# VectorE adds three pieces of squares ahead of TensorE; ranks written in order, a shorter inverse deviation, later row weights

## Chip, cores and metric

One Trainium2 chip, all 8 cores, each running the same program on its own eighth of the work. The metric is the device time of the slowest core in microseconds (us); the median of three runs is compared. TensorE is called PE, VectorE DVE, ScalarE ACT, GpSimd POOL and SyncE SP.

## The reference, cut to what matters

A block with a layer norm, a linear-decay attention with an RMS norm and an output product, and a mixture of 8 experts with a shared expert, for 8 sequences of 1024 tokens by 256 features:

```python
xn = _layernorm(x)
logits = xf @ w_gate.T
scores = softmax(logits)
s = (scores + expert_bias)          # 4 groups of 2 experts
top_groups = top_k(max-2 sums of the groups, 2)
topk_idx = top_k(s with the other groups masked, 2)
counts = bincount(topk_idx)
routed_in = xf[flat_idx] * weights
h = silu(grouped_mm(routed_in, w1, counts)) * grouped_mm(routed_in, w3, counts)
out = shared.at[flat_idx].add(grouped_mm(h, w2, counts))
x = x + attention(xn) + ffn(xn)
```

The flat list of (token, expert) pairs is cut into experts by the counts alone, and the scatter adds every pair's row to the output row whose number is the expert's. So each core writes its own 1024 tokens, and beside them one routed row, for which the routing of all 8192 tokens has to be known on every core.

## The kernel before

All tokens are held feature by feature (`xt`, two halves of 128 features, 8192 tokens). Routing works on them in seven pieces of 1024 tokens (`PIECES`; the core's own 1024 come from `xnt`). For a piece j, ACT squares it (`squares(j)`, L355) into `sq` or `sq_b`, and PE multiplies both the piece (`route_x(j)`) and its squares (`route_squares(j)`) by small weights (both L880), so that one PSUM bank `l_bank` collects, for each token, eight logits, the mean and the mean square. Each of `route_x` and `route_squares` is two halves of features by four groups of columns, eight products of 128x256.

The tokens are cut into two batches: batch 0 is chunks 0 and 1 (own tokens and pieces 1 to 3), batch 1 chunks 2 and 3 (pieces 4 to 7). A batch's bank is copied by ACT (`copy_logits`, L367), transposed by PE (`route_transposes`, L918) and then worked through on DVE, in one hand-written order:

- `route_stats(b)`: variance, then its inverse square root by a guess on the bits and three Newton steps of three operations (L591, L593, L595); `route_scale(b)` (L604) scales the logits and lets ACT take the exponential (`router_exp(b)`, L372).
- `route_scores(b)` (L611 to L616), `route_groups(b)` (L625 to L647) and `route_ranks(b)` (L667 to L694): sums, group ranks and expert ranks by comparisons, in bf16. Three operations write their result with steps: L637 (group ranks), L684 and L689 (expert ranks).
- `own_part(b)` and `route_rows(b)` (L699 to L711): the rank of the core's own expert, the place of each pair (`place`), and the weight of each pair's row; `row_parts(b)` splits the weight in two (L715, L717).

Between the two batches stand `gate_mul(i, m)` (L507), products for the shared expert. After both, DVE waits for the counts of all experts (L822, L824) and then builds a chunk's selection weights (`weights(q)`, L803 to L814), which PE transposes (`weight_transposes(q)`, L1078) and uses in `gather` (L1094) and `reduce` (L1109).

PE's order is written by hand too. After the routing products come the last parts of the shared expert's first product (`up_part`, L868), then L1016, and the own tokens' output: `o_part(0)`, `d_part(0)`, `o_part(1)`, `d_part(1)` and so on (L925), each of eight records. `o_part` writes one bank, `o_bank`; `o_part(1)` waits until ACT has drained `o_part(0)` (`o_drained`, L423).

ACT's order around that place is: two `silu` (L360), `row_act` and `row_up` (L414, L415), `router_exp(1)` with a table load ahead of it (L372), and only then `drain_o(0)` (L423):

```python
            router_exp(1)
            ...
            act.wait_ge(rms_ready, 1)
            drain_o(0)
```

SP's queue loads the pieces first; the expert weights w1 and w3 follow when the last piece has landed, and w2 goes into `sq` once five `route_squares` are done.

Of the kernel before, what the change touches and what calls it, by code (L numbers as in the profile page):

```python
# [7 lines left out]
KC = DIM // P  # L8
# [29 lines left out]
RSQRT_GUESS = 1597463007.0  # L38


# [4 lines left out]
OWN_TILES = NT * TT  # L45
# [3 lines left out]
def build(nc, x_t, x_own, x_row, small, w_up, w_down, w_o, w1, w2, w3, identity, consts, out_own, out_row):  # L49
# [13 lines left out]
    with ctx:  # L63
# [3 lines left out]
        def sem(name):  # L67
            return ctx.enter_context(nc.semaphore(name))
# [159 lines left out]
        o_added, y_ready = sem("o_added"), sem("y_ready")  # L228
        sq_ready = sem("sq_ready")
        x_routed, sq_routed = sem("x_routed"), sem("sq_routed")  # L230
# [104 lines left out]
        def _(act):  # L335
# [33 lines left out]
            def router_exp(b):  # L369
                act.wait_ge(scaled, b + 1)  # L370
                at = slice(CT * BATCHES[b][0], CT * BATCHES[b][1])
                A.activation(prob[:, at, :], prob[:, at, :], ACT.Exp).then_inc(exp_ready, 1)  # L372

# [98 lines left out]
        def _(dve):  # L472
# [95 lines left out]
            def route_stats(b):  # L568

                stat = lt[b].rearrange("p (t r) -> p t r", r=SLOT)[:, :, 0:STAT * (tiles_of(b) // CT)]  # L570
                stat = stat.rearrange("p t (a r) -> p a t r", r=STAT)
                mean, square, raw = stat[:, :, :, EO], stat[:, :, :, EO + 1], stat[:, :, :, 0:E]
                x, nx, y, t = of(b, var), of(b, half_var), of(b, tok_rstd), of(b, newton_t)
                dve.wait_ge(lt_ready, b + 1)
                mark(b, V.tensor_copy(by_chunk(b, newton_t), mean))
                after(b)
                mark(b, V.scalar_tensor_tensor(x, t, -1.0, t, ALU.mult, ALU.mult))
                after(b)
                mark(b, V.scalar_tensor_tensor(by_chunk(b, var), by_chunk(b, var), LN_EPS, square, ALU.add, ALU.add))
# [3 lines left out]
                mark(b, V.tensor_scalar(nx, x, -0.5, None, ALU.mult))  # L583
                after(b, 2)
                V.tensor_tensor(of(b, prob).rearrange("p (a t) e -> p a t e", t=CT), stat[:, :, :, 0:EO],
                                by_chunk(b, top).unsqueeze(3).to_broadcast([P, tiles_of(b) // CT, CT, EO]),
                                ALU.subtract).then_inc(lt_read, 1)
                after(b)

                for _ in range(3):  # L590
                    mark(b, V.tensor_tensor(t, y, y, ALU.mult))  # L591
                    after(b)
                    mark(b, V.tensor_tensor(t, t, nx, ALU.mult))  # L593
                    after(b)
                    mark(b, V.scalar_tensor_tensor(y, t, 1.5, y, ALU.add, ALU.mult))  # L595
                    after(b)
                if b == 0:
                    mark(b, V.memset(tok_rstd[:, 0:OWN_TILES], 1.0))
                    after(b)
# [19 lines left out]
            def route_groups(b):  # L619
# [16 lines left out]
                mark(b, V.tensor_tensor(rk[:, :, 2:4], far[:, 0], far[:, 1], ALU.add))  # L636
                mark(b, V.scalar_tensor_tensor(rk[:, :, 0:2].rearrange("p t i -> p i t"), far[:, :, :, 0], -1.0,  # L637
                                               far[:, :, :, 1], ALU.mult, ALU.subtract))
                after(b)
# [10 lines left out]
            def route_ranks(b):  # L650
# [50 lines left out]

            def route_rows(b):
# [4 lines left out]
                V.tensor_tensor(of(b, place), of(b, pos), of(b, own_rank), ALU.add).then_inc(row_ready, 1)  # L707
                chosen = of(b, prob)[:, :, E]
# [69 lines left out]
            route_scale(0)  # L778
            read_mean_squares()
            gate_mul(0, 1)  # L780
            route_scores(0)
            route_groups(0)
            route_ranks(0)
            own_part(0)
            route_rows(0)
            row_parts(0)
# [7 lines left out]
            own_part(1)  # L794
            route_rows(1)
            row_parts(1)

# [27 lines left out]
            dve.wait_ge(ends_sb, 1)  # L825
            dve.wait_ge(row_ready, 2 * NB)
# [26 lines left out]
        def _(pe):  # L853
# [54 lines left out]
            def route_squares(j, stop=False):  # L908

                a, h = j // 2, j % 2  # L910
                pe.wait_ge(sq_ready, j)
                route_products(a, [wsq[:, :]] * KC, [sq_of[a][:, k, :] for k in range(KC)], slice(h, h + 1),
                               stop=stop).then_inc(sq_routed, 1)
# [79 lines left out]
            route_x(4, start=True)  # L993
            route_squares(4)
            pe.wait_ge(silu_ready, 1)
            up_part(1, 0, 0)
            route_x(5)
            route_squares(5)
            route_x(6)
            pe.wait_ge(h_ready, 1)  # L1000
            up_part(1, 0, 1)
            route_squares(6)
            route_x(7)
            route_squares(7, stop=True)
            pe.wait_ge(silu_ready, 2)
            up_part(1, 1, 0, [0])
            route_transposes(1)
            up_part(1, 1, 0, [1])
            up_part(1, 1, 1)
# [214 lines left out]
```

## Time and profile before

| what | us |
|---|---|
| median of 3 runs (lowest to highest) | 78.15 (78.11 to 78.59) |
| the profiled execution's own time | 78.31 |
| span of the profiled core (core 3, the slowest) | 76.5 |
| spans of all cores | 75.4 to 76.5 |
| busy: PE, DVE, ACT, POOL | 71.2, 59.2, 47.6, 9.7 |

The span runs from the first to the last instruction of a core; the execution's time is 1.8 us longer. A row of the timeline gives the start within the span, the duration, engine, line, operation, output and input tiles, and in brackets how long the engine sat idle before it and what released it. Matmul records count two for a float32 product.

### The profile page before, as it was taken

The numbers are of one execution on the slowest core, as the hardware profiler recorded it, in microseconds if no ns is written. First come the engines' busy times: TensorE is split into PE (matmuls) and PEld (weight loads), VectorE is DVE, ScalarE is ACT, GpSimd is POOL, SyncE is SP. The second block draws the span as 40 slices with busy tenths as digits, with TensorE's granted clock in tenths as the row PEclk, the third lists the DMA queues.
The fourth block names the chain that finished last, engine by engine and source line by source line (L and its number), as shares of the span: only waits on it lengthen the run. The fifth ranks groups of instructions, "written<-read, shape, count | busy, mean of one in ns | idle before, by whom it ended". The sixth has DMA issues, their size and how long they took to land.

```text
span 76.5 us, 1901 instructions; the slowest of 8 cores (75.4 to 76.5 us)
## 1 busy us (share of the span) xinstructions
PE 71.2 (93%) x744; PEld 46.1 (60%) x744; DVE 59.2 (77%) x197; ACT 47.6 (62%) x69; POOL 9.7 (13%) x30
## 2 busy tenths in 40 slices
PE   3999896999999999999999999999799999999970
PEld 3999742636553453534453887358486777767750
DVE  2076767899999588699999999999989998982210
ACT  0296655399992959949493759835546644769200
POOL 6017227400000003500000200000700000000000
PEclk9999999999999999999999999999999999999999
DMA  1899999999999899830999894000000024032100
GB/s 13 248 195 276 319 305 276 306 353 351 381 304 347 308 317 349 291 116 11 302 246 296 233 385 173 17 0 0 0 9 4 0 102 172 0 137 107 39 9 1
DMA packets 4681, 13.96 MB, mean 182 GB/s; under 512 B 568, under 2 KB 832, under 8 KB 4544
## 3 DMA queue, kind: packets, MB, share of 16 engines
q1 hardware_dynamic: 4216, 13.63, 55.9%
q10 hardware_dynamic: 456, 0.21, 1.3%
q8 instruction: 6, 0.10, 0.6%
q14 instruction: 3, 0.02, 0.1%
HBM read 12.79 MB, written 1.05 MB: 181 GB/s over the span
## 4 chain that ended last, share of the span: by engine, by line
PE 75%; DMA 10%; POOL 3%; ACT 3%; DVE 2%; SPq 2%; issue 1%; POOLq 0%; DVEq 0%
PE pair L925 18%; PE pair L880 17%; PE pair L868 16%; DMA own<-x_own 10%; PE pair L1109 6%; PE pair L1094 4%; PE pair L1078 3%; PE pair L1036 2%; PE pair L1059 2%; PE pair L948 2%; ACT xn L383 1%; PE pair L859 1%; PE pair L889 1%; PE pair L918 1%; SPq L261 1%
## 5 line engine op out<-in xcount | busy, mean ns | idle before, releaser
L868 PE MATMUL pair<-xnt,wup 128*128 128x512 f32 x32 | 15.9, 611 | 0.0
L469 ACT ACTIVATE xt<-pair 128x1024 f32<-128x1024 f32 (+1 forms) x9 | 8.1, 929 | 3.9 <-PE pair L1094 3.9
L948 PE MATMUL pair<-ones 128*128 128x128 f32 x48 | 8.5, 335 | 1.3 <-DVE ones_b L722 1.3
L948 PEld LDWEIGHTS pair<-ones 128*128 128x128 f32 x48 | 7.6, 243 | 1.5 <-DVE ones_b L722 1.3
L355 ACT ACTIVATE sq_b<-xt 128x2048 f32<-128x2048 f32 x4 | 7.6, 1908 | 1.1 <-DMA xt<-x_t 1.0
L925 PE MATMUL pair<-wdn,xn 128*128 128x256 f32 x32 | 8.1, 392 | 0.0
L925 PE MATMUL pair<-wo,e_sb 128*128 128x256 f32 x32 | 8.0, 389 | 0.0
L868 PEld LDWEIGHTS pair<-xnt,wup 128*128 128x128 f32 x32 | 5.3, 190 | 4.6 <-issue 4.3
L880 PE MATMUL pair<-xt,wgx 128*32 128x256 f32 x112 | 7.4, 382 | 0.0
L925 PEld LDWEIGHTS pair<-wdn,xn 128*128 128x128 f32 x32 | 5.7, 189 | 1.7 <-issue 0.8
L925 PEld LDWEIGHTS pair<-wo,e_sb 128*128 128x128 f32 x32 | 5.7, 190 | 1.1 <-ACT xt L423 0.2
L355 ACT ACTIVATE sq<-xt 128x2048 f32<-128x2048 f32 x3 | 5.7, 1909 | 0.8 <-DMA xt<-x_t 0.8
L486 DVE BATCH_NORM_STATS2 stats<-own 128x6 f32<-128x256 f32 x8 | 3.0, 418 | 3.7 <-DMA own<-x_own 3.7
L880 PEld LDWEIGHTS pair<-xt,wgx 128*32 128x32 f32 x112 | 3.3, 109 | 3.4 <-issue 1.5
L1109 PE MATMUL pair<-xt,ws 128*32 128x128 f32 x128 | 4.9, 278 | 0.0
L383 ACT ACTIVATE xn<-own,shift,rstd 128x256 f32<-128x256 f32 x5 | 2.9, 597 | 2.9 <-POOL shift L305 2.9
L880 PE MATMUL pair<-sq_b,wsq 128*32 128x256 f32 x64 | 4.2, 380 | 0.0
L1094 PE MATMUL pair<-a_blk,ws_tr_sb 64*128 64x256 f32 x32 | 3.7, 322 | 0.0
L1109 PEld LDWEIGHTS pair<-xt,ws 128*32 128x32 f32 x128 | 3.1, 109 | 1.1 <-issue 0.3
L859 PE MATMUL pair<-ident,xn 128*128 128x128 f32 x16 | 2.5, 281 | 1.2 <-ACT xn L383 1.2
L317 POOL TENSOR_TENSOR rms<-rms,power 128x8 f32<-128x8 f32 x1 | 1.6, 1633 | 15.7 <-DVE rms L543 15.7
L428 ACT ACTIVATE xt<-pair 128x512 f32<-128x512 f32 x3 | 1.8, 598 | 2.9 <-PE pair L925 2.9
(182 smaller groups left out, 127.6 us busy)
## 6 DMA issues: line engine op xcount, KB each, us to landing
xt<-x_t SPq DMA_DIRECT2D x7, 1024.0 KB, 17.7
xt<-w SPq DMA_DIRECT2D x4, 512.0 KB, 8.2
own<-x_own SPq DMA_DIRECT2D x4, 256.0 KB, 5.8
sq<-w SPq DMA_DIRECT2D x1, 1024.0 KB, 12.7
out_own<-own SPq DMA_DIRECT2D x4, 256.0 KB
wup<-w_up SPq DMA_DIRECT2D x1, 512.0 KB, 7.6
wdn<-w_down SPq DMA_DIRECT2D x1, 256.0 KB, 21.4
wo<-w_o SPq DMA_DIRECT2D x1, 256.0 KB, 18.8
```

What stands on the lines that cost most here:

```text
L355: A.activation(sq_of[a][:, :, h * HALF:h * HALF + HALF], xt[:, :, HALF * j:HALF * j + HALF], ACT.Square).then_inc(sq_ready, 1)
L383: A.activation(xn[:, n, :], own[:, n, :], ACT.Identity, bias=shift[:, n:n + 1], scale=rstd[:, n:n + 1]).then_inc(xn_ready[i], 1)
L469: A.activation(s_rows[:, n % ROW_BUFS, part], z[n % 2][:, part], ACT.Silu).then_inc(row_act_ready, 1)
L486: V.bn_stats(stats[:, t, :], own[:, t, :]).then_inc(stat_step, 1)
L859: last = T.transpose(tp[i // 2][k][:, (at + t) * P:(at + t + 1) * P], xn[:, OT * i + t, k * P:(k + 1) * P], ident)
L868: last = T.matmul(up[i][2 * m + n], wup[:, k, cols], xnt[:, i, k, :], start=(k == 0), stop=(k == KC - 1))
L880: last = T.matmul(to[:, halves, :], w[:, SLOT * slot:SLOT * slot + SLOT], groups[:, c, halves, :], start=(start and j == 0), stop=(stop an ...
L925: last = T.matmul(bank_of[:, t * DIM:(t + 1) * DIM], rows_of(t, k), w[:, k, :], start=(k == 0), stop=(k == KC - 1))
L948: T.matmul(bank[6][:, 0:P], ones[:, :], ones[:, :], start=True, stop=True)
L1078: last = T.transpose(p_wst[:, j * P:(j + 1) * P], ws[:, t:t + 4, :].rearrange("p t r -> p (t r)"), ident)
L1094: last = T.matmul(z[n % 2][:, u * TILE + j * DIM:u * TILE + (j + 1) * DIM], ws_t[q][rows_u, at * P:(at + 1) * P], a_blk[rows_u, :, :].rear ...
L1109: last = T.matmul(p_acc[SLOT * c:SLOT * c + SLOT, :], ws[:, 8 * n + j, :], s_rows[:, n % ROW_BUFS, at * HID:(at + 1) * HID], start=(n == 0 ...
```

## The change

Four things are changed; nothing else moves.

1. For pieces 4, 5 and 6, DVE adds the two halves of features of the squares (`sum_squares(j)`, 128x1024 float32, in place), and PE then multiplies one half, four products in place of eight. PE's order is written anew so that each of these stands later. On DVE the three sums stand ahead of `route_scores(0)`, behind it, and ahead of `route_groups(0)`, and `gate_mul(0, 1)` comes behind `route_scores(0)`.
2. The inverse deviation takes seven operations in place of nine: a polynomial step of four and one Newton step of three. Its result is off by a constant factor, which the exponential's scale takes back.
3. The three operations with stepped writes (now L653, L700, L705) write in order and read with steps.
4. `route_rows(b)` is cut in two. Batch 1's row weights and their split (four operations) come behind `weights(0)` and `weights(1)`.

```diff
+SUMMED = (4, 5, 6)
+            def sum_squares(j):
+                dve.wait_ge(sq_ready, j)
+                at = slice(HALF * (j % 2), HALF * (j % 2) + HALF)
+                s = sq_of[j // 2]
+                V.tensor_tensor(s[:, 0, at], s[:, 0, at], s[:, 1, at], ALU.add).then_inc(sq_added, 1)
...
-                for _ in range(3):
-                    mark(b, V.tensor_tensor(t, y, y, ALU.mult))
-                    mark(b, V.tensor_tensor(t, t, nx, ALU.mult))
-                    mark(b, V.scalar_tensor_tensor(y, t, 1.5, y, ALU.add, ALU.mult))
+                mark(b, V.tensor_tensor(t, y, y, ALU.mult))
+                mark(b, V.tensor_tensor(t, t, x, ALU.mult))
+                mark(b, V.scalar_tensor_tensor(t, t, -10.0 / 3.0, t, ALU.add, ALU.mult))
+                mark(b, V.scalar_tensor_tensor(y, t, 5.0, y, ALU.add, ALU.mult))
+                mark(b, V.tensor_tensor(t, y, y, ALU.mult))
+                mark(b, V.tensor_tensor(t, t, nx, ALU.mult))
+                mark(b, V.scalar_tensor_tensor(y, t, 1.5, y, ALU.add, ALU.mult))
...
-                mark(b, V.scalar_tensor_tensor(r[:, :, 0:4].rearrange("p t i -> p i t"), by_j[:, :, :, 0], -1.0,
-                                               by_j[:, :, :, 1], ALU.mult, ALU.subtract))
+                mark(b, V.scalar_tensor_tensor(r[:, :, 0:4], by_j[:, :, :, 0].rearrange("p i t -> p t i"), -1.0,
+                                               by_j[:, :, :, 1].rearrange("p i t -> p t i"), ALU.mult, ALU.subtract))
...
-                low = r_pairs[:, :, 0, :].rearrange("p x i -> p i x")
-                mark(b, V.tensor_tensor(low, low, pairs_j, ALU.subtract))
+                low = r_pairs[:, :, 0, :]
+                mark(b, V.tensor_tensor(low, low, pairs_j.rearrange("p i x -> p x i"), ALU.subtract))
...
             weights(0)
             weights(1)
+            route_rows(1)
+            row_parts(1)
+            dve.wait_ge(row_ready, 2 * NB)
...
+                halves = range(KC)
+                if j in SUMMED:
+                    pe.wait_ge(sq_added, SUMMED.index(j) + 1)
+                    halves = range(1)
```

DVE before, from the scaled logits of batch 0 (L604) to its group sums (L625); L507 is `gate_mul(0, 1)`, L611 to L616 the scores:

```order
L604 TENSOR_TENSOR prob<-prob,tok_rstd 128x288
L543 TENSOR_SCALAR rms<-pair 128x8
L507 TENSOR_TENSOR xn<-xn,pair 128x512
L611 TENSOR_REDUCE total<-prob 128x32
L613 TENSOR_TENSOR score<-total,par 128x256
L616 TENSOR_TENSOR score<-score,prob 128x256
L625 TENSOR_TENSOR gscore<-score 128x128
```

The same stretch now (L620 is the scaling, L553 a sum of squares, L627 to L632 the scores, L641 the group sums):

```order
L620 TENSOR_TENSOR prob<-prob,tok_rstd 128x288
L545 TENSOR_SCALAR rms<-pair 128x8
L553 TENSOR_TENSOR sq<-sq 128x1024
L627 TENSOR_REDUCE total<-prob 128x32
L629 TENSOR_TENSOR score<-total,par 128x256
L632 TENSOR_TENSOR score<-score,prob 128x256
L553 TENSOR_TENSOR sq<-sq 128x1024
L509 TENSOR_TENSOR xn<-xn,pair 128x512
L553 TENSOR_TENSOR sq_b<-sq_b 128x1024
L641 TENSOR_TENSOR gscore<-score 128x128
```

One sum takes the place of `gate_mul(0, 1)` ahead of the scores; two sums and `gate_mul(0, 1)` now stand between the scores and the group sums.

PE before, from the products of piece 4 to the second half of batch 1's transposes (L880 with `xt` is `route_x`, with `sq` or `sq_b` is `route_squares`, L868 is `up_part`, L918 the transposes):

```order
L880 MATMUL pair<-xt,wgx 32x256 x8
L880 MATMUL pair<-sq,wsq 32x256 x8
L868 MATMUL pair<-xnt,wup 128x512 x2
L880 MATMUL pair<-xt,wgx 32x256 x8
L880 MATMUL pair<-sq,wsq 32x256 x8
L880 MATMUL pair<-xt,wgx 32x256 x8
L868 MATMUL pair<-xnt,wup 128x512 x2
L880 MATMUL pair<-sq_b,wsq 32x256 x8
L880 MATMUL pair<-xt,wgx 32x256 x8
L880 MATMUL pair<-sq_b,wsq 32x256 x8
L868 MATMUL pair<-xnt,wup 128x512
L918 MATMUL pair<-ident,l_sb 128x128 x4
```

The same stretch now (L905, L893 and L948 in place of L880, L868 and L918):

```order
L905 MATMUL pair<-xt,wgx 32x256 x8
L893 MATMUL pair<-xnt,wup 128x512 x2
L905 MATMUL pair<-xt,wgx 32x256 x8
L893 MATMUL pair<-xnt,wup 128x512 x2
L905 MATMUL pair<-sq,wsq 32x256 x4
L905 MATMUL pair<-xt,wgx 32x256 x8
L905 MATMUL pair<-sq,wsq 32x256 x4
L905 MATMUL pair<-xt,wgx 32x256 x8
L893 MATMUL pair<-xnt,wup 128x512
L905 MATMUL pair<-sq_b,wsq 32x256 x12
L893 MATMUL pair<-xnt,wup 128x512
L948 MATMUL pair<-ident,l_sb 128x128 x4
```

Three groups of eight products of squares are four each, and stand one or more groups later; the last x12 is four for piece 6 and eight for piece 7.

## Rows read from the trace of the kernel before

**Rows 1.** The page, chain that ended last, shares of the span by engine.

```profile
PE 75%; DMA 10%; POOL 3%; ACT 3%; DVE 2%; SPq 2%; issue 1%; POOLq 0%; DVEq 0%
```

**Rows 2.** Timeline, 42 to 47 us, where batch 1's exponential holds ACT (core 3).

```profile
42.45 0.18 DVE L591 TENSOR_TENSOR newton_t<-tok_rstd 128x32 f32<-128x32 f32 x1
...
44.74 0.46 DVE L604 TENSOR_TENSOR prob<-prob,tok_rstd 128x288 f32<-128x288 f32 x1
...
44.77 1.99 PE L925 MATMUL pair<-wdn,xn 128*128 128x256 f32 x8
45.12 1.28 DVE L507 TENSOR_TENSOR xn<-xn,pair 128x512 f32<-128x512 f32 x2
45.23 0.44 ACT L372 ACTIVATE prob<-prob 128x288 f32<-128x288 f32 x1 [0.93 <-DVE prob L604]
45.70 0.84 ACT L423 ACTIVATE xt<-pair,rms 128x256 f32<-128x256 f32 x2
...
46.60 1.99 PE L925 MATMUL pair<-wo,e_sb 128*128 128x256 f32 x8
```

**Rows 3.** Timeline of DVE, 29 to 33 us, around batch 0's scores.

```profile
29.79 0.68 DVE L507 TENSOR_TENSOR xn<-xn,pair 128x512 f32<-128x512 f32 x1
31.25 0.42 DVE L611 TENSOR_REDUCE total<-prob 128x32 f32<-128x256 f32 x1 [0.79 <-ACT prob L372]
...
32.62 0.30 DVE L625 TENSOR_TENSOR gscore<-score 128x128 f32<-128x128 f32 x1
```

**Rows 4.** Timeline of ACT, 30 to 33 us, batch 0's exponential.

```profile
30.78 0.44 ACT L372 ACTIVATE prob<-prob 128x288 f32<-128x288 f32 x1
31.12 1.90 ACT L355 ACTIVATE sq_b<-xt 128x2048 f32<-128x2048 f32 x1
```

**Rows 5.** Timeline of DVE, 22 to 24 us, an addition of 128x1024 and its follower.

```profile
22.31 1.23 DVE L539 TENSOR_TENSOR xt<-xt 128x1024 f32<-128x1024 f32 x1
23.45 0.17 DVE L766 COPY row_t<-pair 128x16 f32<-128x16 f32 x1
```

**Rows 6.** DVE groups by line and shape, 25 to 60 us: busy, mean ns.

```profile
L684 DVE SCALAR_TENSOR_TENSOR rank<-xt 128x128 bf16<-128x128 bf16 x2 | 1.5, 732 | 0.0
L689 DVE TENSOR_TENSOR rank<-rank,xt 128x128 bf16<-128x128 bf16 x2 | 0.9, 444 | 0.0
L625 DVE TENSOR_TENSOR gscore<-score 128x128 f32<-128x128 f32 x2 | 0.6, 296 | 0.1
L637 DVE SCALAR_TENSOR_TENSOR grank<-xt 128x64 bf16<-128x64 bf16 x2 | 0.6, 292 | 0.0
L709 DVE SCALAR_TENSOR_TENSOR row_w<-own_rank,cst,prob 128x32 f32<-128x32 f32 x2 | 0.5, 268 | 0.0
L711 DVE TENSOR_TENSOR row_w<-row_w,total 128x32 f32<-128x32 f32 x2 | 0.4, 194 | 0.1
```

**Rows 7.** Chain that ended last, in order of time: start, us, what.

```profile
26.58 1.86 PE pair L880 x32
...
58.01 0.65 PE pair L1078 x4
...
61.25 0.44 PE pair L1078 x4
```

**Rows 8.** Timeline of DVE, at 61.7 us.

```profile
61.73 0.69 DVE L819 CAST ws_tr_sb<-pair 128x512 fp32r<-128x512 f32 x1
```

**Rows 9.** Core 0: PE's last products, and the granted clock (third from the end).

```profile
71.83 1.07 PE L1059 MATMUL pair<-sq 128*1 128x64 f32 x64
...
74.50:75.00 0.50, 0.00 (x0) 0.00 (x0) 0.00 (x0) 0.00 (x0) 0.00 (x0) 1.00 0.01 2
75.00:75.40 0.40, 0.00 (x0) 0.00 (x0) 0.00 (x0) 0.00 (x0) 0.00 (x0) 0.60 0.00 0
```

**Rows 10.** Core 3, first products (L948) by half microseconds: PE busy and records.

```profile
4.30:4.80 0.50, 0.50 (x4) 0.50 (x4) 1.00 0.95 215
...
5.30:5.80 0.50, 0.50 (x7) 0.50 (x7) 1.00 0.62 199
```

**Rows 11.** Core 1, timeline of ACT: batch 1's exponential.

```profile
44.56 0.44 ACT L372 ACTIVATE prob<-prob 128x288 f32<-128x288 f32 x1 [0.29 <-DVE prob L604]
```

More of the change, by code:

```diff
@@ L38 @@
 RSQRT_GUESS = 1597463007.0
+RSQRT_UNIT = 3.0 / 8.0
 C_HEADS, C_LIMIT, C_GLIMIT, C_OWN, C_OWN_LIMIT, C_POS, C_SEL, C_END = 0, 128, 136, 140, 148, 149, 213, 221
@@ L371, in router_exp @@
                 at = slice(CT * BATCHES[b][0], CT * BATCHES[b][1])
-                A.activation(prob[:, at, :], prob[:, at, :], ACT.Exp).then_inc(exp_ready, 1)
+                A.activation(prob[:, at, :], prob[:, at, :], ACT.Exp, scale=RSQRT_UNIT).then_inc(exp_ready, 1)
             act.wait_ge(small_in, 16)
@@ L588, in route_stats @@
                 after(b)
-                for _ in range(3):
-                    mark(b, V.tensor_tensor(t, y, y, ALU.mult))
-                    after(b)
-                    mark(b, V.tensor_tensor(t, t, nx, ALU.mult))
-                    after(b)
-                    mark(b, V.scalar_tensor_tensor(y, t, 1.5, y, ALU.add, ALU.mult))
-                    after(b)
+                mark(b, V.tensor_tensor(t, y, y, ALU.mult))
+                after(b)
+                mark(b, V.tensor_tensor(t, t, x, ALU.mult))
+                after(b)
+                mark(b, V.scalar_tensor_tensor(t, t, -10.0 / 3.0, t, ALU.add, ALU.mult))
+                after(b)
+                mark(b, V.scalar_tensor_tensor(y, t, 5.0, y, ALU.add, ALU.mult))
+                after(b)
+                mark(b, V.tensor_tensor(t, y, y, ALU.mult))
+                after(b)
+                mark(b, V.tensor_tensor(t, t, nx, ALU.mult))
+                after(b)
+                mark(b, V.scalar_tensor_tensor(y, t, 1.5, y, ALU.add, ALU.mult))
+                after(b)
                 if b == 0:
-                    mark(b, V.memset(tok_rstd[:, 0:OWN_TILES], 1.0))
+                    mark(b, V.memset(tok_rstd[:, 0:OWN_TILES], 1.0 / RSQRT_UNIT))
                     after(b)
@@ L636, in route_groups @@
                 mark(b, V.tensor_tensor(rk[:, :, 2:4], far[:, 0], far[:, 1], ALU.add))
-                mark(b, V.scalar_tensor_tensor(rk[:, :, 0:2].rearrange("p t i -> p i t"), far[:, :, :, 0], -1.0,
-                                               far[:, :, :, 1], ALU.mult, ALU.subtract))
+                mark(b, V.scalar_tensor_tensor(rk[:, :, 0:2], far[:, :, :, 0].rearrange("p i t -> p t i"), -1.0,
+                                               far[:, :, :, 1].rearrange("p i t -> p t i"), ALU.mult, ALU.subtract))
                 after(b)
@@ L707, in route_rows @@
                 V.tensor_tensor(of(b, place), of(b, pos), of(b, own_rank), ALU.add).then_inc(row_ready, 1)
+            def route_rows(b):
                 chosen = of(b, prob)[:, :, E]
@@ L779, in _ @@
             read_mean_squares()
+            sum_squares(4)
+            route_scores(0)
+            sum_squares(5)
             gate_mul(0, 1)
-            route_scores(0)
+            sum_squares(6)
             route_groups(0)
@@ L784, in _ @@
             own_part(0)
+            route_places(0)
             route_rows(0)
@@ L794, in _ @@
             own_part(1)
-            route_rows(1)
-            row_parts(1)
+            route_places(1)
             def weights(q):
@@ L910, in route_squares @@
                 a, h = j // 2, j % 2
-                pe.wait_ge(sq_ready, j)
-                route_products(a, [wsq[:, :]] * KC, [sq_of[a][:, k, :] for k in range(KC)], slice(h, h + 1),
+                halves = range(KC)
+                if j in SUMMED:
+                    pe.wait_ge(sq_added, SUMMED.index(j) + 1)
+                    halves = range(1)
+                else:
+                    pe.wait_ge(sq_ready, j)
+                route_products(a, [wsq[:, :] for _ in halves], [sq_of[a][:, k, :] for k in halves], slice(h, h + 1),
                                stop=stop).then_inc(sq_routed, 1)
@@ L997, in _ @@
             route_x(5)
-            route_squares(5)
-            route_x(6)
             pe.wait_ge(h_ready, 1)
             up_part(1, 0, 1)
-            route_squares(6)
+            route_squares(4)
+            route_x(6)
+            route_squares(5)
             route_x(7)
-            route_squares(7, stop=True)
             pe.wait_ge(silu_ready, 2)
             up_part(1, 1, 0, [0])
+            route_squares(6)
+            route_squares(7, stop=True)
+            up_part(1, 1, 0, [1])
             route_transposes(1)
-            up_part(1, 1, 0, [1])
             up_part(1, 1, 1)
```

9 lines of the change are left out of this document (4 added, 5 removed).

## The prediction

> **What bounds the kernel now.** I read the shares of the chain first: PE carries 75% of it [rows 1], so at first sight fewer products are time. Then I looked for places where PE only just gets what it needs, as a shorter PE is worth nothing behind such a place. The timeline between 42 and 47 us has one. PE's `d_part(0)` starts at 44.77 and `o_part(1)` follows at 46.60 without a gap, but `o_part(1)` needs `o_bank` emptied, and ACT's drain ends at 45.70 + 0.84 = 46.54, only 0.06 us earlier [rows 2]. ACT cannot drain sooner: its exponential of batch 1 stands ahead of the drain in its queue and begins at 45.23, after ACT has been idle 0.93 us for DVE's scaled logits (L604, 44.74) [rows 2]. So DVE's routing work up to L604 of batch 1, then exponential, then drain, ends together with PE's own work. Whatever DVE gains or loses before L604 moves `o_part(1)`; whatever PE saves before it turns into waiting.
>
> How far back that DVE chain reaches: at 31.25 DVE waits 0.79 us for batch 0's exponential [rows 3], which itself shows no wait for DVE when it starts at 30.78 [rows 4]. From 31.25 to 44.74 I see no wait on DVE. So what DVE does before 31.25 is covered as long as it fits, and all that it does from there to L604 counts.
>
> **The change part by part.**
>
> *Sums of squares, DVE.* The nearest row is an addition of the same shape and type, L539: 1.23 us, its follower starting 1.14 us after it [rows 5]. The first sum takes the place of `gate_mul(0, 1)`: before, 29.79 to 31.25 held 0.68 of work and 0.79 of waiting [rows 3], room of 1.46 for 1.23. It is free. If that cover went, it would cost up to 1.23. The second and third sum and the displaced `gate_mul(0, 1)` come behind 31.25: 2 x 1.14, and 1.28 / 2 = 0.64 for the product [rows 2, 5], together **+2.92**. Their inputs are there: the square of piece 6 is ACT's next operation after the exponential, done at 31.12 + 1.90 = 33.0 [rows 4], and the third sum begins at 32.62 + 1.14 + 0.64 = 34.4.
>
> *Inverse deviation.* Batch 0's two operations less lie before 31.25 and only lengthen the wait for the exponential: 0. Batch 1's count: nine take 44.74 - 42.45 = 2.29, so two are 0.51 [rows 2]: **-0.51**. The new operations are of the same kinds on the same 32 elements.
>
> *Ranks in order.* Before, the three stepped writes cost 732 + 444 + 292 = 1468 ns in a batch [rows 6]. An unstepped operation costs 194 ns at 32 elements and 296 at 128, so 160 plus 1.06 per element. If the new form is unstepped in price, it is 296 + 296 + 228 = 820: -0.65. But now the reads are stepped, and the one row with a far-stepped SBUF read, L709 (one input picked out of rows of nine floats), takes 268 where L711 takes 194: 2.3 ns more per element, 3.4 in all. At that price: 160 + 128 x 3.4 twice, and 160 + 64 x 3.4, 1.57 us: +0.1. L709 also reads a column of scalars, which may be part of its extra, so I take the rate half way, 2.2 ns: 442 + 442 + 301 = 1.19 us: **-0.28** for batch 0. Batch 1's lies behind L604 of batch 1.
>
> The Trainium skill, Advanced Engine Details and Errata, section Memory Cachelines, says that SBUF is accessed in lines of 16 bytes, that a line has to be hit at least twice running to hide the access, and that a stride which meets a new line each time pays. The steps of 128 bytes in the new reads do that. By that rule they could pay what the stepped writes pay now; that is a rival below, priced from rows.
>
> The sum at L604 of batch 1: 2.92 - 0.51 - 0.28 = **+2.13** us (1.8 to 2.5 with the two ends for the ranks; 2.85 with the rival's). ACT and the drain follow, and `o_part(1)` starts at 46.60 + 2.1 = 48.7.
>
> *Products saved, PE.* The 32 records at 26.58 are 16 products, one group of piece 4 and one of its squares: 1.86 us, 0.93 for a group of eight [rows 7]. Each of the three cuts halves a group, 0.465: -1.4, less what PE waits for the second sum, which ends at 32.62 + 1.23 = 33.85, about when PE comes to it; I allow 0.2. PE then is ready for `o_part(1)` at 46.60 - 1.2 = 45.4 and **waits until 48.7, some 3.3 us**. The saving is lost there.
>
> *Row weights of batch 1.* Moved from ahead of `weights(0)` to behind `weights(1)`, some 0.85 us (four operations of 182 to 268 ns, L709 and L711 among them [rows 6]). Before, the transposes at 58.01 take 0.65 where the same take 0.44 at 61.25 [rows 7]: 0.2 of waiting for `ws`. That goes: **-0.2**. What is late next: DVE's copy of the second transposes at 61.73, with PE's transposes ending at 61.69 [rows 7, 8]. DVE comes there with 2.13 and batch 1's -0.28, at 63.58; PE's transposes end at 61.69 + 2.13 - 0.2 = 63.62. Again level, so no more is won or lost. If reads are dearer, DVE is late here too. No DMA moves to another place in its queue; w2 waits for the fifth group of squares, which still comes before the landings of w1 and w3 end.
>
> *The clock.* In the trace of before PE is never idle for 3 us in mid-run. At the end it is: on core 0 its last products end at 71.83 + 1.07 = 72.9, and the granted clock, full until 75.0, is 0.60 on the average of 75.0 to 75.4 [rows 9], so it went from the higher level (2.4 GHz) to the lower (1.2) about 2.2 us after the last product. With a wait of 3.3 us the same can happen in mid-run. No row shows how long it stays low when PE works again. The nearest are core 3's first products: 4 records in half a microsecond before 5.3 us and 7 after [rows 10], so a slower pace for 4.0 us from the first product at 1.3, though the clock's column reads full there. If a low stretch in mid-run lasts as long, at half the clock it loses 2.0; at the pace of these rows (4 of 7) 1.7. Part of it would fall into the wait, and the core that loses its clock need not be the latest; I take **+1.1**, bounds 0 and 2.0.
>
> Sums: against the profiled 78.31, the wait alone gives 78.31 + 2.13 - 0.2 = 80.24, and with the clock 81.34. The median of the runs is 0.16 below the profiled execution, so **80.1** and **81.2**.
>
> **The rivals.**
>
> *The wait without the clock: 80.1* (79.7 to 80.5). For it: the fall at the end is seen on core 0 and the clock's mean on core 3 is full. Against: 3.3 us is longer than the 2.2 after which it fell. Chance 0.27.
>
> *Stepped reads as dear as stepped writes.* L684 costs 4.5 ns per element; at that price the three operations take 732 + 732 + 446 = 1910, +0.44 in a batch [rows 6]. `o_part(1)` comes at +2.85, and DVE, with another 0.44 in batch 1, is late for the counts by as much: +3.2 in all, 81.4 without the clock and 82.5 with it. For it: L709. Against: L709's own extra is half of that, and its column of scalars may be part of it. Chance 0.12.
>
> *No change to tell.* Transfers that land earlier than in this execution let the exponential of batch 0 start earlier, and with it DVE's chain. Core 1 shows such a state: its exponential of batch 1 begins at 44.56 after only 0.29 of waiting [rows 11], 0.7 earlier than on core 3. If the slowest core is such a one, +2.13 becomes 1.4, and with ranks at the cheap end 0.9: 78.9. Chance 0.10.
>
> *Faster.* The saved products carry to the end. That needs the drain to end by 45.4, so L604 of batch 1 1.1 us earlier than before, where I count 2.1 later: DVE would have to give back 3.3 us more than I see, by additions that cost far under the 1.23 of L539. The time would be 78.31 - 1.2 - 0.16 = 76.95 (PE's 1.2 is the most it can bring). For it: DVE's long 732 ns writes and the seven operations are real savings. Against: every row of that size takes 1.2. Chance 0.09.
>
> **How the numbers follow.** The forecast, wait and clock, has 0.42, its own range 80.6 to 82.2. A measurement here can tell about 1% (0.8 us) from no change. Slower by over 1%: 0.42 + 0.27 + 0.12 = 0.81; within 1%: 0.10; faster by over 1%: 0.09. The range goes from 78.8, which leaves out the faster case and the lower half of no change, to 82.6, the dearest reads with the clock.
>
> **What would show it.** Right: ACT idle ahead of batch 1's exponential for about 4 us, `o_part(1)` some 2 us later than 46.60, PE idle some 3 us before it, the three sums 1.2 us each, the granted clock below full in a stretch after the idle. The transposes of `ws` without a wait. Wrong: L604 of batch 1 not later than 45.5, or the wait made good after 50 us. The rank operations settle their own term: 300 ns, 450 or over 700.

## The result, and the profile after

The changed kernel takes 80.18 us (median of four executions, 80.02 to 80.54) where the kernel before takes 78.33 in the same runs (78.11 to 78.59): ratio 1.0248, 95% interval 1.0209 to 1.0287, so slower. The forecast was 81.2, its range 78.8 to 82.6; the likeliest case's own range, 80.6 to 82.2, was missed by 0.4. A repeat (below) gave 1.0255. Medians are over all executions, while the ratios leave out those in which one die's cores ran over 1% longer than the other's at a lower clock, or which took over 1.5% more than the kernel's fastest (two of the repeat's six), so a ratio need not be that of the two medians beside it.

The profiled execution took 80.25, its span is 78.5 on core 4, and core 3, whose rows stand ahead of the prediction, ends after 78.2. The page's shares of the chain that ended last have moved from PE to DVE and the loads, against [rows 1]:

```profile
PE 33%; DMA 25%; DVE 18%; SPq 7%; ACT 6%; issue 5%; POOL 1%; POOLq 0%; DVEq 0%; ACTq 0%
```

The timeline of core 3 answers to [rows 2 to 5] and [rows 7]. L553 is a sum of squares, L620 scales the logits, L374 is the exponential, L425 the drain and L955 `o_part` and `d_part`; L905 is a routing product, L836 the last write of `ws` for a chunk and L1108 the transposes of `ws`:

```profile
27.17 1.07 PE L905 MATMUL pair<-xt,wgx 128*32 128x256 f32 x16
...
30.00 1.22 DVE L553 TENSOR_TENSOR sq<-sq 128x1024 f32<-128x1024 f32 x1
30.95 0.45 ACT L374 ACTIVATE prob<-prob 128x288 f32<-128x288 f32 x1
31.43 0.42 DVE L627 TENSOR_REDUCE total<-prob 128x32 f32<-128x256 f32 x1 [0.21 <-ACT prob L374]
...
32.80 1.22 DVE L553 TENSOR_TENSOR sq<-sq 128x1024 f32<-128x1024 f32 x1
33.95 0.68 DVE L509 TENSOR_TENSOR xn<-xn,pair 128x512 f32<-128x512 f32 x1
34.54 1.22 DVE L553 TENSOR_TENSOR sq_b<-sq_b 128x1024 f32<-128x1024 f32 x1
35.68 0.28 DVE L641 TENSOR_TENSOR gscore<-score 128x128 f32<-128x128 f32 x1
...
44.47 1.99 PE L955 MATMUL pair<-wdn,xn 128*128 128x256 f32 x8
...
45.07 0.18 DVE L599 TENSOR_TENSOR newton_t<-tok_rstd 128x32 f32<-128x32 f32 x1
...
46.64 0.46 DVE L620 TENSOR_TENSOR prob<-prob,tok_rstd 128x288 f32<-128x288 f32 x1
...
47.13 0.45 ACT L374 ACTIVATE prob<-prob 128x288 f32<-128x288 f32 x1 [3.12 <-DVE prob L620]
47.60 0.84 ACT L425 ACTIVATE xt<-pair,rms 128x256 f32<-128x256 f32 x2
48.50 1.99 PE L955 MATMUL pair<-wo,e_sb 128*128 128x256 f32 x8 [2.04 <-ACT xt L425]
...
58.27 0.28 DVE L836 TENSOR_TENSOR ws<-hot,row_wl 128x128 f32<-128x128 f32 x1
...
59.77 0.60 PE L1108 MATMUL pair<-ident,ws 128*128 128x128 f32 x4
```

Read it from the bracket at 48.50 backwards. PE waits 2.04 us for the drain (L425); the drain follows the exponential in ACT's queue; and the exponential has waited 3.12 us for DVE's scaled logits. Before, the logits came at 44.74, now at 46.64. In the eight cores PE's wait at this place is 1.57 to 2.04 us. Between 32.80 and 35.68 stand the two sums and the product for the shared expert that DVE now does ahead of them: 2.88 us.

DVE's groups (core 4, 25 to 62 us), mean ns of one, answer to [rows 5, 6]; the last three are the operations that now write in order and read with steps:

```profile
L553 DVE TENSOR_TENSOR sq<-sq 128x1024 f32<-128x1024 f32 x2 | 2.4, 1220 | 0.0
...
L700 DVE SCALAR_TENSOR_TENSOR rank<-xt 128x128 bf16<-128x128 bf16 x2 | 0.8, 378 | 0.0
...
L705 DVE TENSOR_TENSOR rank<-rank,xt 128x128 bf16<-128x128 bf16 x2 | 0.6, 287 | 0.0
L653 DVE SCALAR_TENSOR_TENSOR grank<-xt 128x64 bf16<-128x64 bf16 x2 | 0.4, 222 | 0.0
```

On core 4 the clock also moved. The windows (start:end, length, then busy time of PE, PEld, DVE, ACT, POOL, and the granted clock third from the end), and below them core 4's timeline of PE (L1066 follows `o_part(1)`):

```profile
46.00:47.00 1.00, 0.00 (x0) 0.00 (x0) 1.00 (x2) 0.97 (x3) 0.00 (x0) 1.00 0.00 0
47.00:48.00 1.00, 0.66 (x3) 0.61 (x4) 0.93 (x4) 0.98 (x2) 0.00 (x0) 0.94 0.02 8
48.00:51.00 3.00, 3.00 (x11) 1.73 (x13) 2.83 (x12) 1.80 (x6) 0.00 (x0) 0.50 0.00 0
51.00:52.00 1.00, 1.00 (x12) 0.24 (x8) 1.00 (x4) 0.49 (x2) 0.00 (x0) 0.85 0.00 0
52.00:54.00 2.00, 2.00 (x14) 1.13 (x7) 1.93 (x10) 0.60 (x1) 0.00 (x0) 1.00 0.00 0
```

```profile
47.34 3.28 PE L955 MATMUL pair<-wo,e_sb 128*128 128x256 f32 x8 [2.02 <-ACT xt L425]
50.54 2.27 PE L1066 MATMUL pair<-xt,row_x 128*32 128x512 f32 x16
52.75 1.99 PE L955 MATMUL pair<-wdn,xn 128*128 128x256 f32 x8
```

The clock is full while PE idles. The 0.94 of 47 to 48 is 0.12 us at half, so it falls at about 47.9, when PE has been working again for half a microsecond; by the 0.85 of 51 to 52 it is full again from about 51.3. The other seven cores have 1.00 from 47 to 54. From 47.34 to 52.75 core 4 needs 5.41 us for what core 3 does in 3.77 (48.50 to 52.27), 1.64 more. But core 4 had come to this place 1.16 earlier than core 3, so it ends only 0.3 later.

### The profile page after: what moved, and what is told of

Its sections match the earlier page's. It is cut to its first block, busy times and chain, and to the rows that moved or that the text cites. A ratio compares the mean times of both kernels' runs of the same rounds, so it can differ in the third digit from the quotient of the medians.

```text
span 78.5 us, 1853 instructions; the slowest of 8 cores (76.7 to 78.5 us)
## 1 busy us (share of the span) xinstructions
PE 72.3 (92%) x720; PEld 47.0 (60%) x720; DVE 60.6 (77%) x196; ACT 47.4 (60%) x69; POOL 10.4 (13%) x30
## 2 busy tenths in 40 slices
DMA packets 4681, 13.96 MB, mean 178 GB/s; under 512 B 568, under 2 KB 832, under 8 KB 4544
## 4 chain that ended last, share of the span: by engine, by line
PE 33%; DMA 25%; DVE 18%; SPq 7%; ACT 6%; issue 5%; POOL 1%; POOLq 0%; DVEq 0%; ACTq 0%
DMA xt<-x_t 25%; PE pair L955 14%; PE pair L1139 6%; SPq L265 4%; PE pair L1124 4%; PE pair L1066 3%; PE pair L1108 2%; ACT sq L357 2%; PE pair L1089 2%; SPq L263 2%; PE pair L978 2%; DVE sq_b L553 1%; ACT xt L425 1%; ACT L374 1%; DVE xt L683 1%
## 5 line engine op out<-in xcount | busy, mean ns | idle before, releaser
L893 PE MATMUL pair<-xnt,wup 128*128 128x512 f32 x32 | 16.2, 614 | 0.0
L955 PE MATMUL pair<-wo,e_sb 128*128 128x256 f32 x32 | 9.3, 437 | 2.0 <-ACT xt L425 2.0
L978 PE MATMUL pair<-ones 128*128 128x128 f32 x48 | 9.4, 362 | 1.3 <-DVE ones_b L741 1.3
L978 PEld LDWEIGHTS pair<-ones 128*128 128x128 f32 x48 | 8.5, 269 | 1.5 <-DVE ones_b L741 1.3
L955 PEld LDWEIGHTS pair<-wo,e_sb 128*128 128x128 f32 x32 | 6.4, 212 | 3.6 <-ACT xt L425 2.4
L955 PE MATMUL pair<-wdn,xn 128*128 128x256 f32 x32 | 8.1, 393 | 0.0
L893 PEld LDWEIGHTS pair<-xnt,wup 128*128 128x128 f32 x32 | 5.2, 190 | 4.5 <-issue 4.2
L905 PE MATMUL pair<-xt,wgx 128*32 128x256 f32 x112 | 7.4, 382 | 0.0
L955 PEld LDWEIGHTS pair<-wdn,xn 128*128 128x128 f32 x32 | 5.7, 190 | 1.7 <-issue 0.8
L905 PEld LDWEIGHTS pair<-xt,wgx 128*32 128x32 f32 x112 | 3.3, 110 | 3.4 <-issue 1.5
L319 POOL TENSOR_TENSOR rms<-rms,power 128x8 f32<-128x8 f32 x1 | 2.5, 2542 | 15.2 <-DVE rms L545 15.2
L425 ACT ACTIVATE xt<-pair,rms 128x256 f32<-128x256 f32 x6 | 2.5, 470 | 2.0 <-PE pair L955 2.0
L905 PE MATMUL pair<-sq_b,wsq 128*32 128x256 f32 x56 | 3.6, 381 | 0.0
L304 POOL TENSOR_TENSOR rstd<-var_eps,power 128x2 f32<-128x2 f32 x4 | 2.9, 722 | 5.2 <-DVE neg_mean L494 5.2
```

What stands on the lines that cost most here:

```text
L304: G.tensor_tensor(rstd[:, at], var_eps[:, at], power[:, :].to_broadcast([P, OT]), ALU.pow)\
L425: A.activation(o_part_sb[:, n, :], o_bank[:, t * DIM:(t + 1) * DIM], ACT.Copy, scale=rms[:, at:at + 1])\
L893: last = T.matmul(up[i][2 * m + n], wup[:, k, cols], xnt[:, i, k, :], start=(k == 0), stop=(k == KC - 1))
L905: last = T.matmul(to[:, halves, :], w[:, SLOT * slot:SLOT * slot + SLOT], groups[:, c, halves, :], start=(start and j == 0), stop=(stop an ...
L955: last = T.matmul(bank_of[:, t * DIM:(t + 1) * DIM], rows_of(t, k), w[:, k, :], start=(k == 0), stop=(k == KC - 1))
L978: T.matmul(bank[6][:, 0:P], ones[:, :], ones[:, :], start=True, stop=True)
```

## The experiments

The theory: DVE's routing up to the scaled logits of batch 1 decides; the first sum lies in DVE's old wait and is free, the other two push the exponential, the drain and so `o_part(1)`. The rivals: another part of the change costs the time; or the clock does; or it is ACT's order, not DVE's work. Unless an edit is called one of the kernel before, it is one of the changed kernel. Ratios are to the kernel before in the same runs.

**No sums, the other three parts kept**

```diff
-SUMMED = (4, 5, 6)
+SUMMED = ()
```

(with DVE's and PE's order of the kernel before)

> The changed kernel without the three sums and with PE's and DVE's order of before around them; the seven operations, the ranks in order and the late row weights stay. Theory (the sums on DVE delay batch 1's scaled logits, and ACT's exponential and drain behind them): the logits come about 1.1 us earlier than before (0.5 from the operations, 0.6 from the ranks), the drain is off PE's way, PE runs through; only PE's own small waits go, so 0.3 to 0.6 us faster than before, ratio to before about 0.995. Rival (the late row weights or the new rank reads cost something later): not faster than before, ratio 1.00 to 1.01.

78.13 against 78.39: 0.9962 (0.9935 to 0.9988). The timeline of core 7, its slowest: the exponential has no bracket, so it no longer waits for DVE, and PE reaches `o_part(1)` without a wait.

```profile
43.05 0.46 DVE L620 TENSOR_TENSOR prob<-prob,tok_rstd 128x288 f32<-128x288 f32 x1
...
44.80 0.44 ACT L374 ACTIVATE prob<-prob 128x288 f32<-128x288 f32 x1
...
47.08 1.89 PE L952 MATMUL pair<-wo,e_sb 128*128 128x256 f32 x8
```

So the loss belongs to the sums, with the orders of DVE and PE that go with them; the rest of the change is a small gain. PE's order alone, which puts the transposes of batch 1 one product later, does not hold DVE up: in the changed kernel core 3's DVE shows no wait from 31.43 to its scaled logits.

**The sums alone**, in the kernel before with the new order of DVE and PE, old inverse deviation, ranks and row weights:

> The kernel before with the three sums, PE's new order and nothing else of the change. Theory: the logits of batch 1 come 2.9 us later, o_part(1) 2.8 us later, PE waits over 3 us ahead of it, ratio to before 1.035 to 1.04. Rival (the saved products of PE carry to the end and the other parts cost the time): 1.0 to 1.2 us faster than before, ratio 0.985.

82.82 against 78.39, ratio 1.0533 (1.0489 to 1.0577), more than expected. Core 7's timeline, from an execution of 81.69:

```profile
47.38 0.44 ACT L373 ACTIVATE prob<-prob 128x288 f32<-128x288 f32 x1 [4.12 <-DVE prob L612]
...
48.74 2.73 PE L941 MATMUL pair<-wo,e_sb 128*128 128x256 f32 x8 [3.03 <-ACT xt L424]
```

The wait is the predicted 3 us here, and the eight records take 2.73 in place of 1.99: in this execution four cores, core 7 among them, had a mean granted clock of 0.975 to 0.979. Parts 2 to 4 are thus worth some 2.2 us in the presence of the sums (1.0533 less 1.0248), though 0.3 without them.

**The wait filled with products.** Two kernels keep PE busy with products of constants into a bank that nobody reads there: eight in the changed kernel, twelve in the sums alone.

```diff
             d_part(0)
+            pe.wait_ge(silu_ready, 4)
+            keep_clock(8)
             o_part(1)
```

> The changed kernel with eight products of ones by ones (128x128) on PE between d_part(0) and o_part(1), which fill most of its wait of 2 us and change no result. Theory (the wait of 2 us is the cost; the clock is lost on one to three of eight cores in some executions, and seldom on the one that ends last): all granted clocks stay at 1.00, and the time falls by 0 to 0.4 us against the changed kernel, ratio to before 1.02 to 1.025. Rival (the clock carries a good part, as the forecast's 1.1 us had it): 1 us or more faster than the changed kernel, ratio 1.012 or less.

79.58 against 78.35: 1.0162 (1.0130 to 1.0193), between the theory (1.02 to 1.025) and the rival (1.012 or less). PE's timeline on core 4, the products and then `o_part(1)` at its old pace of 1.99 with 0.52 of wait left:

```profile
45.69 1.95 PE L978 MATMUL pair<-ones 128*128 128x128 f32 x16
...
48.16 1.99 PE L955 MATMUL pair<-wo,e_sb 128*128 128x256 f32 x8 [0.52 <-ACT xt L425]
```

> The kernel with the sums alone and twelve such products in the wait ahead of o_part(1), which is 3.0 us there. Theory: most clocks of that kernel's executions were below 1 (0.975 to 0.979, some 0.958), because its wait is longer; with them kept, the time falls from 82.8 to 81.0 to 81.4, ratio to before 1.033 to 1.04, and that is the wait itself. Rival (the extra over the 2.9 us of the wait comes from something else in the sums): stays at 82.4 or more, ratio 1.05.

80.89: 1.0347 (1.0312 to 1.0382). So of the 1.0533 of the sums alone some 1.5 us is the clock and 2.7 the wait; in the changed kernel the same difference is 0.0086 or 0.7 us, with an error of 0.4, for the clock, and 1.3 for the wait. Parts 2 to 4 thus take about half of the wait away, 1.4 us.

**The changed kernel again**, unedited, with the clocks of every execution:

> The changed kernel itself, unedited, to see what the clock costs in it execution by execution: which cores' mean granted clock falls to 0.978 is recorded for each. Theory (the loss of clock on a core adds about 0.7 us to the slowest core): executions with no core at 0.978 take 79.4 to 80.0, as the kernel with products in the wait did (1.0162), and those with one or more take 80.1 to 81.0. Rival (the loss is covered, as the two executions with full clocks at 80.02 and 80.54 beside two without at 80.11 and 80.25 say): both kinds agree within 0.2 us, and the products in the wait gain by something else.

| executions (us) | no core under 0.997 | one or more cores at 0.975 to 0.979 |
|---|---|---|
| of the result | 80.02, 80.54 | 80.25, 80.11 |
| of the repeat (before: 78.25) | 79.69, 79.76 | 80.34, 80.87, 81.06, 81.21 |

The repeat speaks for the theory: 79.7 with full clocks, 80.3 and above without. The first four executions do not: 80.54 came with full clocks. Over the eight that enter the two ratios the means are 80.00 and 80.39, so the clock is worth 0.4 where it falls (0.6 with 81.06 and 81.21, which enter no ratio), 0.9 by the repeat alone, and it fell in half of these eight. Why 80.54 came about is open. In the repeat's profiled execution (81.21) the five cores that lost their clock had waited 2.28 to 2.31 us at `o_part(1)`, the three that kept it 1.79 to 2.11.

**The drain first.** ACT drains `o_part(0)` and copies two small tiles ahead of the exponential of batch 1, so that PE no longer hangs on DVE at `o_part(1)`; the small `silu` that loads the next table moves behind the exponential with it:

```diff
-            router_exp(1)
             ...
             drain_o(0)
             ...
             A.activation(row_rms[:, :], p_ms_row, ACT.Copy).then_inc(row_ht_ready, 1)
+            router_exp(1)
```

> The changed kernel with ACT's drain of o_part(0) and the two small copies behind it put ahead of batch 1's exponential. Theory: PE's wait of 2 us ahead of o_part(1) goes, but DVE's chain to the picked experts is as late as it was, so PE waits at the counts instead, 1.5 us or so; 0.3 to 0.8 us faster than the changed kernel, ratio to before about 1.015 to 1.02. Rival (ACT's order alone is the cause): all of the 2 us comes back, ratio to before 1.00 or less.

79.75 against 78.39: 1.0167 (1.0127 to 1.0206). Core 0, the slowest of an execution of 80.88; L709 is in this kernel the choice of experts (`picked`), which the counts need:

```profile
46.37 0.44 ACT L374 ACTIVATE prob<-prob 128x288 f32<-128x288 f32 x1 [1.00 <-DVE prob L619]
...
55.11 0.40 PE L1078 MATMUL pair<-picked,ones_b 128*128 128x128 bf16 x4 [2.02 <-DVE picked L709]
```

The wait at `o_part(1)` is gone and comes back at the counts, 2.02 us here and 1.56 to 1.59 on the other seven cores, where `o_part(1)` had 1.57 to 2.04. DVE's own length is the bound; the drain is only the first place where PE meets it.

**One sum, two sums, and both with the drain first.** One sum: piece 4 alone, behind `gate_mul(0, 1)` and ahead of the scores; two: pieces 4 and 5, the second behind the scores. In both, `gate_mul(0, 1)` is back ahead of the scores, and PE's order is that of the kernel before but for the squares of the summed pieces, which stand later.

```diff
-SUMMED = (4, 5, 6)
+SUMMED = (4,)
+            gate_mul(0, 1)
             sum_squares(4)
             route_scores(0)
-            sum_squares(5)
-            gate_mul(0, 1)
-            sum_squares(6)
```

> The changed kernel with the sum for piece 4 only, behind gate_mul(0, 1) and ahead of batch 0's scores, pieces 5 and 6 as before. Theory: this sum fits into the wait for batch 0's exponential (late by 0.3 us at most), the logits of batch 1 still come 0.7 us earlier than before, so PE's saved half group (0.46 us) counts in full: 0.7 to 1.1 us faster than before, ratio 0.987 to 0.992, and 0.4 us below the kernel without sums. Rival (products saved in routing never reach the end): the same as the kernel without sums.

77.73 against 78.39: 0.9917 (0.9882 to 0.9952), under both kernels, though under the one without sums by only 0.35 us, with an error as large. In core 6's timeline batch 1's exponential and `o_part(1)` have no wait, and the sum stands ahead of the scores (L627):

```profile
30.19 0.45 ACT L374 ACTIVATE prob<-prob 128x288 f32<-128x288 f32 x1
30.24 1.22 DVE L553 TENSOR_TENSOR sq<-sq 128x1024 f32<-128x1024 f32 x1
...
31.38 0.41 DVE L627 TENSOR_REDUCE total<-prob 128x32 f32<-128x256 f32 x1
...
43.72 0.46 DVE L620 TENSOR_TENSOR prob<-prob,tok_rstd 128x288 f32<-128x288 f32 x1
...
44.21 0.44 ACT L374 ACTIVATE prob<-prob 128x288 f32<-128x288 f32 x1
...
46.47 1.89 PE L953 MATMUL pair<-wo,e_sb 128*128 128x256 f32 x8
```

This sum does not lie wholly in DVE's old wait. Batch 0's exponential ends at 30.19 + 0.45 = 30.64, and the scores start 0.74 us behind it (0.23 to 0.75 on the eight cores), where they follow within 0.03 when DVE waits for it [rows 3, 4]. So on core 6 some 0.7 us of the sum is paid on DVE's chain. It costs nothing at the end because parts 2 and 3 take more out of that chain (0.57 and 0.58 us, worked out below): the drain ends at 44.68 + 0.84 = 45.52, 0.95 us ahead of `o_part(1)`.

> As the kernel with one sum, with the sum for piece 5 too, behind batch 0's scores, and ACT's drain ahead of batch 1's exponential. Theory: the second sum adds 1.1 us to DVE's chain; the drain no longer hangs on it, but the picked experts do, which had 1.3 us to spare with one sum; PE gains 0.46 and then waits 0.3 at the counts: within 0.3 us of the kernel with one sum, ratio to before 0.988 to 0.995. Rival (what counts is PE's work, DVE has room): 0.4 us faster than with one sum, ratio 0.986. Rival (the drain ahead of the exponential delays something else): slower than with one sum, ratio 0.997 or more.

78.59 against 78.35: 1.0027 (0.9999 to 1.0056), some 0.85 us over one sum and against my theory of that moment. Two things differed, so the two runs that follow take one each.

> Sums of pieces 4 and 5, ACT's order as in the changed kernel. Theory (DVE's chain to the scaled logits of batch 1 decides): with one sum they came at 43.72; the second sum stands behind the room ahead of the scores and adds 1.22, so 44.94, against 44.74 in the kernel before. o_part(1) then starts at 46.8 and PE's saving of 0.9 is lost in a wait of about 1 us there: within 0.4 us of the kernel before, ratio 1.000 to 1.006, and about the same as two sums with the drain first (1.0027). Rival (the order of ACT cost that time, not the second sum): near the kernel with one sum, ratio 0.990 to 0.995, with little wait at o_part(1).

78.59 against 78.26: 1.0038 (1.0014 to 1.0062), as the theory had it; the wait at `o_part(1)` is 0.60 where it expected about 1. Core 2, its slowest:

```profile
45.60 0.44 ACT L374 ACTIVATE prob<-prob 128x288 f32<-128x288 f32 x1 [1.69 <-DVE prob L620]
...
46.96 1.99 PE L954 MATMUL pair<-wo,e_sb 128*128 128x256 f32 x8 [0.60 <-ACT xt L425]
```

> One sum (piece 4) with ACT's drain ahead of the exponential of batch 1. Theory (one sum leaves no wait at o_part(1), so there is nothing for an earlier drain to win; the exponential comes about 0.5 later and DVE with it): within 0.3 us of one sum alone (0.9917), ratio 0.990 to 0.996. Rival (the drain first delays DVE, and DVE is what the end waits for): 0.8 us more than one sum alone, ratio 1.000 to 1.004, with a wait of 0.5 to 1 us at the counts and behind them.

78.68 against 78.26: 1.0053 (1.0035 to 1.0071). Here the rival held. Core 4, its slowest (L423 is the drain, L626 the first operation of the scores, L709 as above):

```profile
44.38 0.84 ACT L423 ACTIVATE xt<-pair,rms 128x256 f32<-128x256 f32 x2 [1.39 <-PE pair L952]
...
46.71 0.44 ACT L374 ACTIVATE prob<-prob 128x288 f32<-128x288 f32 x1
47.18 0.42 DVE L626 TENSOR_REDUCE total<-prob 128x32 f32<-128x256 f32 x1 [1.70 <-ACT prob L374]
...
54.87 0.40 PE L1076 MATMUL pair<-picked,ones_b 128*128 128x128 bf16 x4 [0.45 <-DVE picked L709]
```

With the drain first ACT has to wait for PE's `o_part(0)`, 1.39 us, before it can do the exponential and the table load ahead of it; the exponential comes at 46.71 where one sum alone has it at 44.21 (core 6). DVE then waits 1.70 for it, and PE for DVE at the counts. The order costs about 1.1 us where DVE is not late. With two sums it takes away PE's 0.60 at `o_part(1)` and gives DVE a wait of 0.80, in the run with both changes, core 7:

```profile
46.87 0.42 DVE L626 TENSOR_REDUCE total<-prob 128x32 f32<-128x256 f32 x1 [0.80 <-ACT prob L374]
```

so the two orders come out alike there (1.0027 and 1.0038).

**Row weights back ahead of the counts** (part 4 undone):

```diff
+            route_rows(1)
+            row_parts(1)
             ...
             weights(0)
             weights(1)
-            route_rows(1)
-            row_parts(1)
```

> The changed kernel with batch 1's row weights and their split back ahead of the counts and the first chunks' weights. Theory: on the changed kernel PE comes to the transposes of the selection weights 1.2 us after they are ready, so 0.86 us more ahead of them stays hidden: the same time as the changed kernel within 0.2 us, ratio to before 1.02 to 1.028. Rival (the late row weights save the 0.2 us that PE waited there, as the forecast put it, or more): 0.3 to 0.9 us slower than the changed kernel, ratio 1.03.

Ratio 1.0241 (1.0189 to 1.0294), where the changed kernel has 1.0248: no difference beyond an error of 0.5 us. As the clock makes these executions uneven, I tried it once more with the eight products:

> Batch 1's row weights back ahead of the counts, with the eight products in the wait so that the clock stays out of the comparison with that kernel (1.0162). Theory (in the changed kernel DVE comes to the counts ahead of PE by more than these four operations take, so their place is worth nothing): ratio 1.013 to 1.019. Rival (their place is worth the predicted 0.2 us or more): 1.019 to 1.024, with a wait of PE at the counts or at the first selection weights.

79.69 against 78.25: 1.0204 (1.0168 to 1.0239), against 1.0162 (1.0130 to 1.0193) with the weights late. The intervals overlap and the value lies on the rival's side, but the wait that the rival wants is on none of the eight cores. Core 3, its slowest, with `ws` written at 59.18 and its transposes without a bracket:

```profile
58.90 0.28 DVE L838 TENSOR_TENSOR ws<-hot,row_wl 128x128 f32<-128x128 f32 x1
...
59.53 0.60 PE L1109 MATMUL pair<-ident,ws 128*128 128x128 f32 x4
```

By the two comparisons part 4 is worth -0.05 us with an error of 0.5, and 0.33 with an error of 0.4: its worth is not settled.

## Why the prediction came out as it did

**The place and the mechanism** were right: DVE's chain to L604 of batch 1, then exponential, drain, `o_part(1)`. The number of sums shows it best: none 0.9962, one 0.9917, two 1.0038, three 1.0248. One sum is carried by what parts 2 and 3 give back, each further one is paid, and with three the displaced `gate_mul(0, 1)` as well.

**The sum at the scaled logits.** Forecast +2.13, measured +1.73: from the exponential of batch 0 to the logits of batch 1 there are 46.64 - 30.95 = 15.69 us, before 44.74 - 30.78 = 13.96 [rows 2, 4]. By terms:

- The first sum free: right. On core 3 it fills 30.00 to 31.22 in the old room and leaves 0.21 of the 0.79 of wait [rows 3]; on six of the eight cores no wait is left, but the scores start at most 0.15 behind the exponential. The room is there because `gate_mul(0, 1)` has left it, and that is paid in the next term.
- Two sums and the product +2.92: 2.88.
- Inverse deviation -0.51: seven operations take 46.64 - 45.07 = 1.57 where nine took 2.29, so -0.72. Of this 0.27 is one operation of before that took 0.46 where its like take 0.18 or 0.19 (the third row below); after, a row weight (L730) is long instead, 0.34 in place of 0.19. Together that is -0.57.
- Ranks -0.28: **mis-sized**, 378 + 287 + 222 = 887 ns where 1468 stood [rows 6], so -0.58 (batch 0 on core 3: 0.39, 0.28 and 0.22 us). I had taken a rate half way between unstepped and L709. Two of the three pay nothing for the steps (287 at 128 elements, 222 at 64; the unstepped L641 takes 290 at 128), and L700 about 0.09. So the extra of L709 does not carry over to these reads. The dear rival asked for 732, 732 and 446 ns and falls. The Trainium skill, Advanced Engine Details and Errata, section Memory Cachelines, has a penalty where each access meets a new line of 16 bytes. The steps here are of 128 bytes; beyond the 0.09 of L700 the trace shows no such penalty.

Together, 2.88 - 0.57 - 0.58 makes the measured +1.73. Three rows of the timeline of the kernel before, core 3, that were not shown ahead and are used here, in the next paragraph and in the last section:

```profile
26.51 1.07 PE L880 MATMUL pair<-xt,wgx 128*32 128x256 f32 x16
...
43.08 0.45 POOL L319 TENSOR_TENSOR row_h<-row_act,row_up 64x128 f32<-64x128 f32 x1 [11.50 <-ACT row_up L415]
43.12 0.46 DVE L591 TENSOR_TENSOR newton_t<-tok_rstd 128x32 f32<-128x32 f32 x1
```

**PE's arrival.** Forecast 45.4 and a wait of 3.3; measured 46.46 (44.47 + 1.99) and 2.04. The saving itself was 0.96 us, not 1.2: from the batch's first routing products to `d_part(0)` there are 44.47 - 27.17 = 17.30, before 44.77 - 26.51 = 18.26 [rows 2]. Of the rest, 0.66 is that PE came to this stretch later in this execution, and 0.16 that the arrival is taken here as start plus duration, which before gives 46.76 and not 46.60. That it would lose all of its saving here was right.

**Row weights -0.2.** From `o_part(1)` to the end core 3 needs 29.7 us, 29.9 before, and the transposes of `ws` have no wait, with 1.2 us to spare (58.55 against 59.77). The saving is there, but the move isn't shown to be its cause: with the weights back in their place the spare is still 0.35. The cheaper ranks of batch 1, counted in the forecast only at the later copy, are enough for it (0.58).

**The wait alone** was forecast at +1.93. The trace of core 3 gives 1.73 - 0.2 = 1.53, the kernel with products 1.3, the four executions with full clocks 80.00 against 78.3, 1.7. The forecast read core 3 and took it for all, and core 3 was the tightest: before, its drain ended 0.06 us ahead of `o_part(1)` [rows 2], on the other seven cores 0.28 to 0.96 ahead, so that there the first part of the delay was covered. Between the two profiled executions core 3's span grew by 1.7 us, those of the six others that kept their clock by 0.8 to 1.5.

**The clock +1.1** was the step that failed in size. The fall in mid-run did happen, and a core that loses its clock loses 1.64, near the 1.7 to 2.0 of the bound. But it hit only some cores, in half the compared executions, and in the profiled one a core that had been early. In the median it is worth some 0.15 to 0.55: measured +1.85 in all, less the 1.3 to 1.7 of the wait (0.7 by the ratio of the kernel with products). So the time came out at 80.18, where the rival without the clock stood (80.1), but not for that rival's reason: both terms were there, each smaller than forecast. That the whole range held the time is owed to its reaching down over the rivals; the likeliest case's sum was 1.0 too high.

**Not faster**, since DVE had 1.46 us of room, and 1.15 more from parts 2 and 3, and was given three times 1.22 and the displaced product. The third rival, cores with more room than core 3, was there in part, as the slacks of 0.28 to 0.96 show; its time of 78.9 was reached in none of the ten executions of the changed kernel, of which the fastest took 79.69.

## What to carry to other kernels

Before moving work from the busiest engine to another, look for the first place where the busy engine already waits for that other one, or would with a few tenths less: behind it the saving is worth nothing, and what the helper gains in work is paid in full. Give the helper what it has to spare at that place, and no more: here one sum (0.9917), which lay partly in a wait of its own and partly in what two other parts of the change had saved. Read the slack on every core, as the slowest core of one execution can be the tightest one. A queue that is put in another order to hide such a wait (the drain first) can move the wait on to the next place, and costs where there was nothing to hide.

## What the runs showed of the hardware that was not expected

- bf16 operands read by VectorE with steps of 128 bytes cost almost nothing (287 ns at 128 elements, 222 at 64, 378 for the form with a scalar), where the same operations with writes in steps of 8, 8 and 16 bytes took 444, 292 and 732 [rows 6].
- After an idle stretch of about 2 us in mid-run TensorE's granted clock fell to half on some cores and not on others: in the profiled execution on core 4 after 2.02 us, not on core 7 after 2.02 or core 3 after 2.04. On core 4 it fell only when the engine had been at work again for 0.5 us, and stayed low until about 51.3 while PE was busy. Eight products of constants in the gap kept it full in 11 executions of 12.
- One operation in DVE's chain takes 0.14 to 0.29 us longer than its like, and it was another one in the changed kernel (on core 3 L730) than before (L591). On all eight cores, before and after, it is the operation that begins while POOL does its one product `row_h` (0.45 us; 43.08 to 43.53 on core 3 before), and it ends 0.03 to 0.06 us behind it. So DVE seems to be held up by POOL there; no run moved that product to show it.
